# A one-core-per-16-images ViT block on eight cores: another order of the steps, and one wait moved to the first step that needs it

**Trace summary.** One profiled execution on the slowest core, in us unless ns is written; L12 is line 12 of the kernel. 1 busy time (PEld: TensorE's weight loads), 2 busy tenths in 40 slices (PEclk: granted clock), 3 DMA queues, 4 the chain that ended last, 5 costly groups with the idle time before them and its releaser, 6 DMA issues. The chain is left out here.

```text
span 513.5 us, 11752 instructions; the slowest of 8 cores (506.4 to 513.5 us)
## 1 busy us (share of the span) xinstructions
PE 460.7 (90%) x4184; PEld 328.4 (64%) x4184; DVE 399.8 (78%) x1000; ACT 381.9 (74%) x836; POOL 264.9 (52%) x266
## 2 busy tenths in 40 slices
PE   3745568899999999999999999999999998998995
PEld 3732544666578756866686668776777674675564
DVE  4348988869887998599869987899689977865653
ACT  3169598579868986898699978996899859846531
POOL 4087847424782474546464556546744631653332
PEclk9858778979999999999999999999999999999999
DMA  7834322030005000230023001400030003000100
GB/s 220 299 92 124 94 103 93 1 98 1 1 1 182 33 2 0 80 133 2 2 82 133 2 1 41 172 2 2 14 107 1 2 1 120 2 2 2 54 1 29
DMA packets 11035, 29.96 MB, mean 58 GB/s; under 512 B 1648, under 2 KB 2736, under 8 KB 10976
## 3 DMA queue, kind: packets, MB, share of 16 engines
q1 hardware_dynamic: 10976, 29.20, 17.5%
HBM read 24.25 MB, written 2.48 MB: 52 GB/s over the span
## 5 line engine op out<-in xcount | busy, mean ns | idle before, releaser
L614 POOL TENSOR_TENSOR fh_lo<-fh,fh_hi 128x384 f16<-128x384 f32 (+1 forms) x96 | 93.8, 979 | 121.5 <-ACT fh_hi L835 121.4
L1085 DVE SCALAR_TENSOR_TENSOR conv<-xpad,cols,conv 128x392 f32<-128x392 f32 x96 | 79.0, 824 | 4.9 <-ACT conv L694 2.3
L1670 PE MATMUL down<-down_hi,fh_hi 128*128 128x192 f16 (+1 forms) x300 | 74.0, 247 | 5.2 <-DVE acc L1292 4.1
L1672 PE MATMUL down<-down_hi,fh_lo 128*128 128x192 f16 (+1 forms) x300 | 73.8, 246 | 0.0
L1671 PE MATMUL down<-down_lo,fh_hi 128*128 128x192 f16 (+1 forms) x300 | 73.8, 246 | 0.0
L835 ACT ACTIVATE fh_hi<-fh 128x384 f16<-128x384 f32 (+1 forms) x96 | 50.3, 523 | 11.7 <-DVE fh L1278 8.2
L1292 DVE SCALAR_TENSOR_TENSOR acc<-down,comb,acc 128x192 f32<-128x192 f32 (+1 forms) x75 | 28.7, 412 | 19.4 <-PE down L1672 18.7
L801 ACT ACTIVATE decay<-cum_all,ncum 98x196 f32<-98x196 f32 x96 | 42.9, 447 | 0.6 <-DVE wgt L1121 0.6
L828 ACT ACTIVATE ft<-gate 128x384 f32<-128x384 f32 (+1 forms) x56 | 27.5, 492 | 19.9 <-PE gate L1653 11.9
L1121 DVE SCALAR_TENSOR_TENSOR wgt<-decay,gm 98x588 f32<-98x588 f32 x48 | 38.6, 808 | 0.6 <-ACT decay L802 0.2
L1670 PEld LDWEIGHTS down<-down_hi,fh_hi 128*128 128x128 f16 (+1 forms) x300 | 29.5, 98 | 12.3 <-issue 6.1
(11 more groups left out here) (294 smaller groups left out, 1532.7 us busy)
## 6 DMA issues: line engine op xcount, KB each, us to landing
patches<-in_patches SPq DMA_DIRECT2D x14, 576.0 KB, 5.3
cum_all<-cum_scratch SPq DMA_DIRECT2D x24, 300.1 KB
out<-acc SPq DMA_DIRECT2D x8, 288.0 KB, 5.2
acc<-h SPq DMA_DIRECT2D x7, 288.0 KB, 2.5
patches<-in_patches SPq DMA_DIRECT2D x6, 192.0 KB, 7.0
cum_all<-in_w SPq DMA_DIRECT2D x2, 547.0 KB, 10.0
ft<-in_experts_gate SPq DMA_DIRECT2D x2, 384.0 KB, 3.5
fh<-in_experts_up SPq DMA_DIRECT2D x2, 384.0 KB, 3.5
```

What stands on the lines that cost most here:

```text
L614: gp.tensor_tensor(fh_lo[:, e % 2, k, c], fh[:, (t - 1) % 2, c], fh_hi[:, e % 2, k, c], ALU.subtract).then_inc(flo_ready.sem, 1)
L1085: ins = V.scalar_tensor_tensor(out, xpad[:, k, :, tap:tap + TOKENS], col["conv_w"][:, TAPS * k + tap:TAPS * k + tap + 1], out, ALU.mult, A ...
L1670: M(out, hi, down_hi[:, w], start=(k == 0), stop=False, skip_group_check=True)
L1672: ins = M(out, lo, down_hi[:, w], start=False, stop=(k == NF - 1), skip_group_check=True)
```

**Timings so far.**

- measured before: 513.66 us, median of 2 runs (512.13 to 515.19)
- profiled execution: its own time 515.25 us, span of its slowest core 513.5 us
- spans of the eight cores: 506.4 to 513.5 us, granted clock 0.950 to 0.967
- busy share: PE 90%, PEld 64%, DVE 78%, ACT 74%, POOL 52%
- matmuls: 4184
- `out<-acc` store, 288 KB: 5.2 us from issue to landing (median of 8)
- `acc<-h` copy, 288 KB: 2.5 us from issue to landing (median of 7)

**Task.**

```python
def _L0_tok_ref(images, W, b, pos):
    emb = jnp.einsum('bnd,hd->bnh', patches, W) + b          # 196 tokens, 768 -> 192
    return emb + pos
def _mamba2(xn, ...):
    zxbcdt = xn @ in_proj_w                                   # z 384, xBC 512, dt 6
    xBC = _silu(_causal_conv1d(xBC, conv_w, conv_b))          # 4 taps
    dt = jax.nn.softplus(dt + dt_bias)
    y = _selective_scan(xh, dt, A, Bm, Cm)                    # 6 heads of 64, state 64
    y = (y + xh * D) * _silu(z)
    y = y * jax.lax.rsqrt(jnp.mean(y * y, axis=-1, keepdims=True) + EPS) * rms_w
    return y @ out_proj_w
h = _L0_tok_ref(x, W, b, pos)
h = h + attn(_layernorm(h))       # x + (mamba2(LN(x)) * sigmoid(LN(x) @ gate_w + gate_b)) @ out_w + out_b
h = h + ffn(_layernorm(h))        # shared expert + top-2 of 3 routed experts, 192 -> 384 -> 192
```

**Patch.** The three lists are rewritten. No step is added or dropped; the work of each step, its tiles and its operands stay. In the steady turn the three `conv`, `soft` and `comb` chains are interleaved otherwise, `cb0` comes after `norm1`, and `store` (of group t-2) moves from behind `d31` to ahead of `ow0`, so that in SyncE's own order it now stands ahead of `cpart` instead of behind it, and `keep` follows `cpart`. In the prologue the step-size chain (`soft0` to `soft11`, `cum`) of group 0 comes earlier and the `piece` steps (splitting of the expert weights) are spread otherwise. The wait for the step sizes (`dta_ready`) and for `y2` of the group before stood at `xt0`; it now stands at whichever `xt` step comes first in the list.

```diff
--- before.py
+++ after.py
@@ -86,11 +86,11 @@
 
 
 ORDER = """
-    embed0 cb0 embed1 norm1 f0 cb1 g1 h0 g0 f1 xn1 w0 h1 xt3 w1 xt2 f2 comb0 cb2 h2 f3 xt0 cb3 h3 w2 ta comb1 tb
-    comb2 w3 cb4 comb3 f4 cb5 f5 xt1 dt w4 h4 w5 d00 y0 y1 soft0 soft1 y2 h5 soft2 x0 f6 s0 s1 s2 comb4 comb5 conv0
-    comb6 f7 d01 h6 comb7 x1 h7 comb8 soft3 x2 comb9 soft4 d10 f8 oa conv1 soft5 h8 gate gb ob f9 soft6 glow soft7
-    d11 h9 conv2 soft8 ss soft9 ow0 h10 f10 f11 soft10 ow1 h11 norm2 soft11 ga f12 d20 split z0 cum xn2 d21 z1 d30
-    cpart t2a t2b bc d31 store z2 base conv3 route keep
+    embed0 embed1 norm1 cb0 f0 g1 h0 cb1 g0 f1 xn1 xt3 h1 w0 xt2 f2 h2 cb2 comb0 w1 f3 ta h3 comb1 w2 tb xt0 w3 cb3
+    cb4 f4 comb2 w4 cb5 f5 xt1 h4 dt w5 comb3 d00 x0 y0 y1 h5 comb4 y2 soft0 s0 f6 comb5 soft1 s1 soft2 conv0 s2 f7
+    soft3 comb6 d01 x1 x2 soft4 comb7 h6 comb8 h7 comb9 soft5 d10 soft6 oa conv1 f8 gate gb soft7 soft8 h8 ob f9 glow
+    soft9 conv2 soft10 d11 ss h9 store ow0 h10 ow1 f10 soft11 f11 h11 norm2 f12 ga split d20 z0 xn2 cum d21 z1 d30
+    cpart keep t2a t2b bc d31 base z2 conv3 route
 """.split()
 EARLY, FRONT, BACK, LATE = -1, 0, 1, 2
 
@@ -123,30 +123,30 @@
 
 PIECES = 11
 PROLOGUE = """
-    embed0@0 scales@0 embed1@0 biasa@0 bias@0 norm1@0 wproj@0 piece0@0 piece1@0 xn1@0 piece2@0 ta@0 tb@0 dt@0
-    piece3@0 piece4@0 soft0@0 piece5@0 soft1@0 x0@0 piece6@0 z0@0 soft2@0 z1@0 x1@0 soft3@0 split@1 x2@0 conv0@0
-    soft4@0 z2@0 gb@0 soft5@0 soft6@0 piece7@0 bc@0 soft7@0 soft8@0 soft9@0 piece8@0 soft10@0 base@0 soft11@0
-    conv1@0 cum@0 cpart@0 conv2@0 piece9@0 piece10@0 conv3@0 cb0@0 embed0@1 embed1@1 xt2@0 xt1@0 xt3@0 norm1@1 cb1@0
-    g0@0 g1@0 ga@0 w0@0 xt0@0 xn1@1 cb2@0 cb3@0 w1@0 split@2 wout@0 w2@0 w3@0 cb4@0 y0@0 ta@1 tb@1 cb5@0 y1@0 w4@0
-    x0@1 w5@0 s0@0 x1@1 s1@0 dt@1 y2@0 soft0@1 x2@1 soft1@1 s2@0 z0@1 z2@1 oa@0 conv0@1 soft2@1 conv1@1 ob@0 soft3@1
-    gate@0 soft4@1 soft5@1 bc@1 glow@0 z1@1 soft6@1 soft7@1 ss@0 base@1 soft8@1 soft9@1 ow0@0 ow1@0 conv2@1 norm2@0
-    soft10@1 embed0@2 soft11@1 gb@1 xn2@0 embed1@2 xt1@1 cum@1 cpart@1 norm1@2 t2a@0 xt0@1 t2b@0 xn1@2 ga@1 conv3@1
-    xt2@1 xt3@1 f0@0 ta@2 tb@2 route@0 h0@0 comb0@0 f1@0 g1@1 g0@1 cb0@1 h1@0 cb1@1 dt@2 w0@1 w1@1 f2@0 cb2@1 h2@0
-    w2@1 comb1@0 f3@0 y0@1 soft0@2 cb3@1 h3@0 f4@0 cb4@1 w3@1 soft1@2 cb5@1 d00@0 soft2@2 w4@1 x0@2 w5@1 x1@2
-    soft3@2 s0@1 comb2@0 comb3@0 soft4@2 comb4@0 conv0@2 y1@1 h4@0 y2@1 f5@0 soft5@2 h5@0 d01@0 s1@1 soft6@2 z0@2
-    s2@1 comb5@0 soft7@2 f6@0 f7@0 h6@0 x2@2 oa@1 soft8@2 conv1@2 h7@0 comb6@0 ob@1 bc@2 soft9@2 soft10@2 gate@1
-    comb7@0 f8@0 glow@1 f9@0 h8@0 ss@1 soft11@2 comb8@0 comb9@0 keep@0 d10@0 split@3 ow0@1 h9@0 d11@0 ow1@1 h10@0
-    f10@0 norm2@1 f11@0 h11@0 f12@0 d20@0 z2@2 cum@2 xn2@1 d21@0 z1@2 cpart@2 conv2@2 d30@0 t2a@1 store@0 t2b@1 gb@2
-    d31@0 base@2 keep@1 ga@2 conv3@2 route@1
+    scales@0 embed0@0 embed1@0 biasa@0 bias@0 norm1@0 wproj@0 piece0@0 xn1@0 piece1@0 piece2@0 ta@0 tb@0 dt@0 soft0@0
+    piece3@0 x0@0 piece4@0 z0@0 soft1@0 soft2@0 soft3@0 piece5@0 soft4@0 soft5@0 soft6@0 soft7@0 x1@0 piece6@0 soft8@0
+    x2@0 conv0@0 soft9@0 split@1 soft10@0 soft11@0 piece7@0 cum@0 bc@0 z1@0 ga@0 conv1@0 z2@0 piece8@0 gb@0 base@0
+    piece9@0 cpart@0 conv2@0 piece10@0 conv3@0 cb0@0 embed0@1 cb1@0 embed1@1 cb2@0 xt2@0 xt1@0 xt3@0 norm1@1 cb3@0
+    g0@0 g1@0 w0@0 w1@0 xt0@0 xn1@1 wout@0 w2@0 w3@0 split@2 keep@0 y0@0 ta@1 tb@1 cb4@0 y1@0 cb5@0 x0@1 w4@0 w5@0
+    x1@1 dt@1 s0@0 y2@0 soft0@1 s1@0 soft1@1 x2@1 s2@0 z0@1 z2@1 oa@0 ob@0 soft2@1 conv0@1 soft3@1 conv1@1 gate@0
+    glow@0 soft4@1 ga@1 soft5@1 soft6@1 bc@1 ss@0 soft7@1 base@1 soft8@1 soft9@1 ow0@0 ow1@0 soft10@1 soft11@1 conv2@1
+    gb@1 norm2@0 embed0@2 xt1@1 xn2@0 embed1@2 cum@1 z1@1 t2a@0 norm1@2 t2b@0 cpart@1 xn1@2 conv3@1 xt0@1 f0@0 h0@0
+    ta@2 tb@2 f1@0 cb0@1 route@0 xt2@1 dt@2 h1@0 xt3@1 g1@1 soft0@2 g0@1 comb0@0 cb1@1 w0@1 w1@1 f2@0 h2@0 w2@1 cb2@1
+    f3@0 comb1@0 h3@0 w3@1 soft1@2 cb3@1 w4@1 soft2@2 cb4@1 y0@1 f4@0 d00@0 cb5@1 x0@2 x1@2 s0@1 soft3@2 w5@1 z0@2
+    conv0@2 soft4@2 y1@1 h4@0 y2@1 f5@0 s1@1 comb2@0 soft5@2 comb3@0 soft6@2 h5@0 comb4@0 s2@1 d01@0 f6@0 f7@0 x2@2
+    comb5@0 soft7@2 oa@1 h6@0 comb6@0 ob@1 comb7@0 conv1@2 soft8@2 gb@2 gate@1 store@0 h7@0 comb8@0 comb9@0 f8@0
+    soft9@2 f9@0 glow@1 h8@0 soft10@2 h9@0 soft11@2 ss@1 d10@0 ow0@1 d11@0 ow1@1 h10@0 split@3 f10@0 norm2@1 f11@0
+    h11@0 d20@0 f12@0 z2@2 xn2@1 z1@2 d21@0 bc@2 conv2@2 d30@0 t2a@1 cum@2 t2b@1 d31@0 cpart@2 base@2 ga@2 keep@1
+    conv3@2 route@1
 """.split()
 EPILOGUE = """
-    xt0@7 xt1@7 g1@7 comb0@6 f0@6 h0@6 g0@7 cb0@7 f1@6 w0@7 h1@6 cb1@7 xt3@7 f2@6 comb1@6 cb2@7 h2@6 w1@7 comb2@6
-    xt2@7 comb3@6 cb3@7 w2@7 w3@7 f3@6 h3@6 comb4@6 cb4@7 w4@7 f4@6 y0@7 store@6 h4@6 y1@7 w5@7 h5@6 cb5@7 f5@6 s0@7
-    d00@6 f6@6 y2@7 comb5@6 s1@7 d01@6 comb6@6 s2@7 f7@6 comb7@6 h6@6 comb8@6 comb9@6 d10@6 ob@7 h7@6 oa@7 gate@7
-    f8@6 glow@7 ss@7 h8@6 ow0@7 ow1@7 norm2@7 f9@6 h9@6 d11@6 f10@6 xn2@7 h10@6 f11@6 d20@6 keep@7 t2a@7 t2b@7 h11@6
-    d21@6 f0@7 h0@7 f12@6 f1@7 route@7 h1@7 d30@6 f2@7 h2@7 f3@7 h3@7 comb0@7 d31@6 comb1@7 f4@7 comb2@7 h4@7
-    comb3@7 f5@7 h5@7 d00@7 comb4@7 comb5@7 h6@7 comb6@7 comb7@7 f6@7 h7@7 f7@7 comb8@7 d01@7 h8@7 f8@7 comb9@7
-    d10@7 f9@7 h9@7 d11@7 f10@7 h10@7 d20@7 f11@7 f12@7 h11@7 d21@7 d30@7 d31@7 store@7
+    xt0@7 xt1@7 xt3@7 f0@6 g1@7 cb0@7 h0@6 g0@7 f1@6 w0@7 h1@6 cb1@7 w1@7 f2@6 h2@6 cb2@7 comb0@6 w2@7 xt2@7 cb3@7
+    w3@7 f3@6 comb1@6 h3@6 comb2@6 f4@6 comb3@6 store@6 h4@6 y0@7 cb4@7 cb5@7 w4@7 y1@7 comb4@6 d00@6 comb5@6 keep@7
+    w5@7 h5@6 s0@7 f5@6 f6@6 y2@7 s1@7 d01@6 s2@7 comb6@6 f7@6 h6@6 comb7@6 comb8@6 h7@6 comb9@6 d10@6 ob@7 oa@7
+    gate@7 f8@6 glow@7 ss@7 ow0@7 h8@6 ow1@7 f9@6 norm2@7 h9@6 f10@6 xn2@7 d11@6 store@7 h10@6 f11@6 d20@6 t2a@7 t2b@7
+    d21@6 h11@6 f0@7 h0@7 f12@6 f1@7 route@7 h1@7 d30@6 f2@7 comb0@7 h2@7 f3@7 d31@6 comb1@7 h3@7 comb2@7 f4@7 h4@7
+    comb3@7 f5@7 h5@7 d00@7 h6@7 f6@7 comb4@7 comb5@7 comb6@7 comb7@7 comb8@7 h7@7 f7@7 d01@7 comb9@7 h8@7 f8@7 d10@7
+    f9@7 h9@7 d11@7 f10@7 d20@7 h10@7 f11@7 f12@7 h11@7 d21@7 d30@7 d31@7
 """.split()
 
 
@@ -163,6 +163,11 @@
 for n, unit in enumerate(pair for pair in SCHEDULE if pair[0] in UNITS):
     BANK[unit] = n % MIX_BANKS
     TURN_IN_BANK[unit] = n // MIX_BANKS + 1
+
+
+def earliest(g, *units):
+
+    return next(step for step, group in SCHEDULE if group == g and step in units)
 
 
 def latest(g, *units, before=None):
@@ -1101,7 +1106,7 @@
 
                 u = f"xt{j}"
                 dve.wait_ge(full.sem(u, g), full.at(u, g))
-                if j == 0:
+                if u == earliest(g, "xt0", "xt1", "xt2", "xt3"):
                     if g:
                         dve.wait_ge(full.sem("y2", g - 1), full.at("y2", g - 1))
                     dve.wait_ge(dta_ready.sem, dta_ready.at(g, 1))
```

**Outcome.** New time over old: 1.0543, so slower.

The kernel became slower: 544.19 us (median) against 515.26 us for the kernel before on the same chips, a ratio of 1.0543 (95% interval 1.051 to 1.0576). The profiled execution's own time is 542.25 us, the span of its slowest core 540.5 us, and all eight cores lie between 530.5 and 540.5 us. Lines of the changed file are numbered five higher than before.

The account below looks back on a forecast made before the run. The prediction took TensorE to bound the steady turns. From 513.7 us it took off 3.5 for the filling and 0.5 for the last stretch and added 1 for ScalarE's wait: 510.7 us, range 502 to 518.

Parts of the forecast that it names:

- TensorE is busy 49.53 of 50 us: Steady turns: TensorE bounds them and matmuls stay, so a new order gives back at most about 0.5 us a turn.
- the broadcast is some 2 us under way: Turn start: broadcast issued at about 269 instead of 264.07, arriving as ScalarE reaches the first decay at about 271.
- ScalarE waits up to 1 us a turn: Steady turns: ScalarE's wait, mostly absorbed by slack, costs 0.2 us a turn over five turns, 1 us.
- strongest way to end slower: Late broadcast holds ScalarE 3 us, TensorE stands 2.5 us in each of five turns: 526 us; slower by over 2% 0.09.
- VectorE's work as fixed: Filling, 60 to 95 us: VectorE busy 29.84 of 35 us with unchanged work, so only about 5 us are open.
- the filling gains 3 to 4 us: Filling: group 0's step-size chain and cumulative sums drawn forward let first decays and scan products start sooner, saving 3 to 4 us.
- the emptying gains 0.5 us: Last stretch: TensorE is idle 5.3 of 38.5 us behind the final down products; 0.5 us gained.
- the moved wait costs nothing: Wait for the step sizes: moving it costs nothing, since they are ready a turn earlier.

**Why the prediction was wrong.**

The forecast was 510.7 us, a little faster than before; the kernel took 544.2 us.

**The main cause.** The kernel went from 515.3 to 544.2 us mostly because of two places at the end of the steady turn. The output store stands ahead of the round trip of the cumulative sums in SyncE's order, so the broadcast that the next turn needs leaves after the last down product; and `base` stands ahead of `z2`, so GpSimd's addition runs on top of VectorE's last convolution tap. With the round trip put ahead of the store again and the addition held until that tap is done, the changed kernel took 526.9 us, 17.3 of the 28.9 us lost. The round trip put back alone gave 536.2 us and the addition held back alone 539.0 us. Counted by the ratios to the kernel before (1.0543 for the changed kernel, then 1.0207, 1.0395 and 1.0459) the three bring back 17.3, 7.6 and 4.3 of 28.0 us. Both places put into the kernel before made that one 529.5 us, the store alone 526.8 us, against 516.3 us beside them.

**That TensorE is busy 49.53 of 50 us, so that the order can give little there and only open waits: right.** The change gained nothing in the five steady turns and lost 15.8 us there (median of the cores). In a whole turn TensorE's idle time went from 0.6 to 4.2 us.

**That the broadcast is some 2 us under way and arrives just as ScalarE reaches the first decay: mis-sized.** In the changed kernel the loads were issued at 280.31 and the first decay could start only at 285.24, 4.9 us later. In two other turns of this core it was 4.5 us (337.79 to 342.33) and 6.1 us (164.72 to 170.84); in the remaining two the load was there when the decay came, 4.0 us after the issue. Over the eight cores it was 3.9 to 6.2 us wherever ScalarE stood for the load, and 3.3 to 6.1 us in the kernel before with the store moved ahead. The forecast had the issue of the loads nearly right (3.1 us behind the issue of the store; it is 2.4 us in the trace), but it took the flight time from no row. The Trainium skill, "DMA: Bandwidth & Descriptors", section "Anatomy of one DMA", gives a fit of about 2.0 us plus bytes over 436e3 per us for a transfer that GpSimd issues, which would make an estimate of 2.7 us for one load of 0.3 MB. These loads, issued by SyncE, took 3.3 us at the least where ScalarE stood for them, and the measurement decides.

**That ScalarE waits up to 1 us a turn and its slack absorbs most of it, 1 us in all: the step that failed.** ScalarE waited 0 to 3.7 us a turn for the load, and the wait went through to TensorE. Slack over a turn is not slack at the start of the turn. ScalarE is busy 46 of 53 us, but its instructions run in order, and the first expert activation stands right behind the first decay. VectorE's gating waits for that, the masks stand behind the gating, and TensorE waits for the bank that the masks empty: 0.55 to 2.83 us a turn, and then up to 0.79 us for the next tile. In the kernel before, the store moved ahead alone cost 10.5 us, 2.1 us a turn over five turns. The forecast named this chain as its strongest way to end slower, with 526 us, and gave too small a chance to it, since it read the slack from a sum of busy times. The store's place alone, in the kernel before, measured 526.8 us; the whole change was 17 us slower than that.

**What the forecast left out: GpSimd against VectorE.** It counted VectorE's work as fixed. Its instructions are the same, yet a turn of them took 48.72 instead of 45.56 us. An addition on GpSimd of 1.41 us begins together with the last tap of the fourth convolution, and the tap takes 1.82 us instead of 0.63, which ScalarE then waits for. The kernel before has the same two instructions, with the addition starting 0.2 us before the tap ends. Making GpSimd wait for the tap, with no change of order, took the wait for the taps from 8.5 to 2.5 us and the kernel from 544.2 to 539.0 us, and from 536.2 to 526.9 us once the load was in time. The Trainium skill, "SBUF — State Buffer", section "SBUF: two separate sides", says that VectorE instructions with two SBUF inputs and GpSimd instructions that read SBUF take a shared port pair as an exclusive lock for a whole instruction. The trace agrees that the tap, which reads `xpad` and `conv`, is held up: it ends 0.4 us after the addition does. That is less than a tap's own 0.63 us, so it is not shown that the tap stood still for the whole of the addition.

**Why the two hide each other.** They follow one another on ScalarE. With the addition held back alone, the wait for the load rose from 4.9 to 10.8 us on the slowest core. With the round trip put back alone, the 8.5 us of waiting for the tap stayed. And a 0.15 us instruction of VectorE in the next norm, which takes 0.85 us in the changed kernel and still does with only the round trip put back or only the addition held, is back at 0.16 us only with both. So 8 and 5 us apart, but 17.3 us together.

**That the filling gains 3 to 4 us, since the cumulative sums come ahead of the second and third convolution: wrong in sign.** The cumulative product of the first group did start earlier on TensorE, at 46.35 instead of 50.13 us. But the step that sends the sums out, `cpart`, did not move forward: it stands between the second and the third convolution in both lists. In the new one the second convolution and two pieces of weights, among other steps, come between the product and it, where before it followed at once, and the rows leave at 58.90 instead of 55.32 us. So the first decays start later. The first line is from the kernel before, the others from the changed one:

```profile
65.44 0.46 ACT L801 ACTIVATE decay<-cum_all,ncum 98x196 f32<-98x196 f32 x1
```

```profile
66.21 1.28 ACT L806 ACT_TABLE_LOAD   x1 [3.98 <-DMA cum_all<-cum_scratch]
67.50 0.46 ACT L806 ACTIVATE decay<-cum_all,ncum 98x196 f32<-98x196 f32 x1
```

The first scan product then waits for a scan input (`xdt`) that stands behind two of VectorE's decay products instead of one. Again the kernel before, then the changed one:

```profile
69.91 0.55 PE L1537 MATMUL mix<-wgt,xdt 98*64 98x196 f32 x4 [1.42 <-DVE wgt L1121]
```

```profile
71.69 0.92 PE L1542 MATMUL mix<-wgt,xdt 98*64 98x196 f32 x4 [7.92 <-DVE xdt L1113]
```

It comes 1.8 us later. The decay products are 1.0 us later, and the place of the scan input behind both makes up the rest. The filling became 4.5 us longer (median of the cores). How that divides over the prologue's moves was not tried.

**That the emptying gains 0.5 us: wrong in sign.** The turn after the five took 3.0 us and the tail 0.8 us longer. With the steady turn of before put back, the turn after the five was back at 56.2 us (56.0 before), so its 3.0 us come with the new steady turn. The tail stayed at 29.7 us, so it belongs to the new epilogue; which of its moves costs it stays open.

**That the moved wait costs nothing: not contradicted.** With the steady turn of before and the moved wait, four of the five turns of the profiled core took 51.4 to 53.5 us, and those before the change 51.8 to 53.5 us. The first took 57.9 against 55.5 us, and in it ScalarE waits 1.6 us for the late load.

**What stays open.** Some 10 us are left with the round trip back and the addition held. On the median core the first store starts 6.3 us later than before, and the five turns take 4.6 us longer (271.9 against 267.4 us), each of the last three 1.2 to 1.4 us on most cores. Part of that is a wait of 1.08 us instead of 0.6 us a turn ahead of a down product. The rest of the new order, the filling and the tail were not tested move by move.

**What to carry to other kernels.**

When steps are reordered in a list that all engines walk, read every engine's own order out of it, the DMA issuer's first: an issue that waits for something late holds up all behind it, and a load that the next turn opens with must stand ahead of it. Take the flight time of such a load from the trace, and the slack from the stretch in which it lands, not from a turn's sum. Where GpSimd and VectorE work side by side, look for pairs that run at the same time: here an addition that came 0.4 us earlier against the taps ran onto the last of them. If two delays follow one another on one engine, undo them together before calling either small.

**What the runs showed of the hardware.**

- A VectorE instruction of 0.63 us took 1.82 us when a GpSimd addition of 1.41 us began with it, and ended 0.4 us after the addition. A 0.15 us instruction on 4 elements a partition took 0.85 us beside GpSimd's 0.91 us subtraction, and ended with it:

```profile
346.14 0.91 POOL L619 TENSOR_TENSOR fh_lo<-fh,fh_hi 128x384 f16<-128x384 f32 x1 [1.43 <-ACT fh_hi L840]
346.22 0.85 DVE L1011 SCALAR_TENSOR_TENSOR small<-small,roots 128x4 f32<-128x4 f32 x1
```

- A broadcast load of 0.3 MB from device memory, behind an output store and a small store on one queue, let its reader start 3.3 to 6.2 us after its issue where the reader stood waiting for it. The store ahead is not needed for a long flight: in the kernel before, with the store behind it, three cores waited for it once, and their decays started 5.3 to 5.7 us after its issue.
